# A hybrid attention and expert kernel: a unit's gated values in two parts in place of three

## The chip, the cores and the metric

The kernel runs on one core of one Trainium2 chip. The metric is the device time of one execution in microseconds, lower is better. The median of the runs shown is 1078.14 us (two runs, 1077.91 to 1078.38).

## The reference

A sequence of 2048 tokens of 128 values goes through four steps, each with a layer norm ahead and a residual added: causal attention without projections, a mixture of experts, full attention with projections, and the same mixture of experts again. The change lies in the mixture of experts, which runs twice:

```python
logits = xf @ router_w.T
scores = softmax(logits)
topk_scores, topk_ids = top_k(scores, 2)
topk_scores = topk_scores / topk_scores.sum(-1, keepdims=True)
cw = (one_hot(topk_ids, 8) * topk_scores[..., None]).sum(1)
for wg, wu, wd, w in experts:            # 8 experts, 128 -> 512 -> 128
    h = silu(xf @ wg) * (xf @ wu)
    out = out + w[:, None] * (h @ wd)
```

## The kernel before

The kernel is written engine by engine, each with its own program and waits on semaphores; within an engine the order is that of the code. Attention runs ahead of each mixture of experts; while it runs, the tokens of finished blocks are routed and scattered to a buffer in memory (slot_rows) in which the tokens of an expert lie together. The experts' stage (ffn) then works in units of 256 tokens of one expert. The number of units depends on the routing, so the loops run over a count that is read from memory.

The hidden width of 512 is four chunks of 128 (FCH = 4). Chunk f has its own PSUM bank f, with the gate product of 256 columns in its first half and the up product in its second. The table FF_PARTS (L39) says which chunks go together as a part, and PARTS is its length. For each unit:

- TensorE (ffn_products) forms the gate and up products, six matmuls per chunk (L1511 to L1513: three terms of a split product for each of gate and up). Ahead of part k it waits until the part's products of the unit before have been read; behind it it signals "gu". Then come turn_tokens(u + 1) (L1501), two transposes of the next unit's gathered tokens, and the down products (L1520), for each part k behind a wait until that part's hidden values stand in hT. One down matmul in the code is two instructions in the profile, 16 per unit. The next unit's gate products wait until its turned tokens have been copied ("zc").
- ScalarE (ffn_act) applies silu to the gate half of the chunks of a part in one instruction (L782), PSUM to sg.
- VectorE (ffn_vector) multiplies sg by the up half of the same part in one instruction (L1204), which gives hT and signals "h". Behind the first part it takes two fields of the next unit's rows (take_fields, L1176) and copies the row numbers of the unit after it (next_rows, L1193), both of which POOL waits for. Behind the last part come copy_tokens (L1180, L1182: the turned tokens of the next unit, in two terms), then the wait for down ("dn") and for the stores of the unit before ("sc"), then row_out (L1214), the two weighted products y (L1216), and move_fields (L1189).
- POOL (move_rows) gathers the unit two ahead with an indirect DMA (L659) as soon as zg is free and its row numbers are there, then stores the two halves of y with indirect DMAs (L673) to choice_rows.

SP loads the stored rows back when all stores of a stage have landed.

Of the kernel before, what the change touches and what calls it, by code (L numbers as in the profile page):

```python
# [35 lines left out]
ROW = Z0 + D  # L36
NO_ROW = TOP_K * N_TOK
FCH = FF // P
FF_PARTS = ((0, FCH - 2), (FCH - 2, FCH - 1), (FCH - 1, FCH))  # L39
PARTS = len(FF_PARTS)  # L40
LN_EPS = 1e-5
SCALE = float(HD) ** -0.5
# [93 lines left out]
def hybrid_kernel(nc, x_in, w_qkv, w_proj, b_proj, router_w, w_gate, w_up, w_down, out):  # L136
# [13 lines left out]
    with ExitStack() as ctx:  # L150
# [559 lines left out]
        def _(act):  # L710
# [61 lines left out]
            def ffn_act(n):  # L772
# [5 lines left out]
                with act.Fori(0, units) as u:  # L778
                    for k in range(PARTS):
                        act.wait_ge(s["gu"], u * PARTS + k + 1)  # L780
                        fs = slice(*FF_PARTS[k])
                        act.activation(sg[:, fs, :], ps[:, fs, 0:UNIT], ACT.Silu).then_inc(s["sl"], 1)  # L782
# [21 lines left out]
        def _(dve):  # L804
# [359 lines left out]
            def ffn_vector(n):  # L1164
# [35 lines left out]
                with dve.Fori(0, units) as u:  # L1200
                    for k in range(PARTS):
                        dve.wait_ge(s["sl"], u * PARTS + k + 1)
                        fs = slice(*FF_PARTS[k])
                        dve.tensor_tensor(hT[:, fs, :], sg[:, fs, :], ps[:, fs, UNIT:2 * UNIT], ALU.mult).then_inc(s["h"], 1)  # L1204
# [70 lines left out]
        def _(pe):  # L1275
# [215 lines left out]
            def ffn_products(n):  # L1491
# [12 lines left out]
                def gate_up(u, e, k):  # L1504

                    pe.wait_ge(s["h"], u * PARTS + k + 1)
                    for f in range(*FF_PARTS[k]):
                        fs = slice(P * f, P * (f + 1))
# [7 lines left out]
                def down(u, e, k):  # L1516
                    pe.wait_ge(s["h"], u * PARTS + k + PARTS + 1)
                    for f in range(*FF_PARTS[k]):
                        for j in range(2):
# [63 lines left out]
```

## Time and profile before

| | |
|---|---|
| median of the runs | 1078.14 us |
| the profiled execution's time | 1080.84 us |
| its span, first to last instruction | 1078.6 us |
| mean granted clock of TensorE | 0.949 |
| busy share of TensorE, VectorE, ScalarE, POOL | 87%, 64%, 76%, 24% |

The span goes through attention (to about 300 us), the first experts' stage (323 to 432), projections and split (to about 475), the second attention (to about 940), the second experts' stage (965 to 1064), and the last loads, sums and stores. The rows further down are from the trace of this execution. Times are microseconds from its start, where a mean is not marked as nanoseconds. PE is TensorE's matmuls, PEld its weight loads, DVE VectorE, ACT ScalarE. An arrow reads "written <- read" between tiles; in brackets stands how long the engine was idle just before, and what released it. Tiles that share storage carry one name: sg, hT, y and zg are views of "ring". Successive matmuls overlap, so the distance of two starts, and not the duration of one, is their price.

### The profile page before, as it was taken

How to read it: one execution, taken by the hardware profiler on the slowest of the kernel's cores; microseconds unless marked ns; L12 is line 12 of the kernel's file. 1: busy time of each engine (PE TensorE's matmuls, PEld its weight loads, DVE VectorE, ACT ScalarE, POOL GpSimd, SP SyncE). 2: the span in 40 equal slices, each digit the busy share in tenths (PEclk: the TensorE clock that was granted, in tenths of full speed). 3: DMA queues.
4: the chain of work that ended last, by engine and by line, in shares of the span. 5: the costliest groups of instructions: out<-in, count | busy, mean ns of one | idle time of the engine just before them, and what ended most of it. 6: DMA issues, size and time to landing. Idle time of an engine off the chain costs nothing.

```text
span 1078.6 us, 20234 instructions
## 1 busy us (share of the span) xinstructions
PE 933.5 (87%) x7039; PEld 383.5 (36%) x7039; DVE 692.5 (64%) x1845; ACT 818.2 (76%) x1028; POOL 262.7 (24%) x366
## 2 busy tenths in 40 slices
PE   2999999999719998669999999999999999629992
PEld 1222222222219997322222222222222222229992
DVE  7263523565535665478998778877887788336654
ACT  2899999999604454179999999999999999315541
POOL 1432451133234555000100012000300040035552
PEclk9999999999959999789999999999999999859996
DMA  7979721643201111379000000000000031101114
GB/s 197 228 218 284 220 74 50 221 131 89 75 29 45 50 55 47 103 238 166 9 9 8 10 11 26 9 2 1 22 1 2 1 99 40 39 31 49 55 50 136
DMA packets 77210, 84.33 MB, mean 78 GB/s; under 512 B 7583, under 2 KB 65288, under 8 KB 77064
## 3 DMA queue, kind: packets, MB, share of 16 engines
q1 hardware_dynamic: 65240, 59.03, 19.7%
q0 software_dynamic: 10848, 23.23, 7.2%
q8 instruction: 50, 0.82, 0.3%
q10 hardware_dynamic: 1040, 0.98, 0.3%
q14 instruction: 32, 0.26, 0.1%
HBM read 38.72 MB, written 44.30 MB: 77 GB/s over the span
## 4 chain that ended last, share of the span: by engine, by line
PE 63%; DVE 12%; ACT 12%; issue 5%; DMA 5%; POOL 2%; SPq 0%; ACTq 0%; DVEq 0%; POOLq 0%
PE ps L1408 25%; PE ps L1376 18%; ACT ring L769 11%; PE ps L1520 5%; PE ps L1511 3%; PE ps L1512 3%; PE ps L1513 3%; DMA choice_rows<-ring,row_out 2%; POOL slot_rows L634 1%; PE ps L1416 1%; PE ps L1501 1%; DMA ring<-slot_rows,row_in 1%; PE ps L1290 1%; DVE temps L996 1%; PE ps L1437 1%
## 5 line engine op out<-in xcount | busy, mean ns | idle before, releaser
L769 ACT ACTIVATE ring<-ps 128x1024 f32<-128x1024 f32 (+3 forms) x832 | 696.8, 1047 | 24.0 <-PE ps L1376 23.4
L1408 PE MATMUL ps<-ring,vs 128*32 128x512 f32 (+3 forms) x3328 | 438.4, 583 | 0.0
L1376 PE MATMUL ps<-qa,ka 51*128 51x512 bf16 (+4 forms) x1664 | 284.6, 376 | 26.9 <-ACT ring L769 8.5
L1376 PEld LDWEIGHTS ps<-qa,ka 51*128 51x128 bf16 (+1 forms) x1664 | 72.6, 93 | 424.1 <-ACT ring L769 396.0
L782 ACT ACTIVATE ring<-ps 128x256 f32<-128x256 f32 (+1 forms) x114 | 52.0, 456 | 121.3 <-PE ps L1513 117.5
L1408 PEld LDWEIGHTS ps<-ring,vs 128*32 128x32 f32 x3328 | 69.7, 108 | 118.1 <-issue 102.3
L996 DVE TENSOR_SCALAR temps<-ps 128x512 f32<-128x512 f32 x78 | 53.5, 686 | 71.8 <-PE ps L1376 71.7
L550 POOL TENSOR_SCALAR_AFFINE_SELECT ring<-ring 128x256 f32<-128x256 f32 x128 | 51.7, 410 | 177.2 <-ACT ring L769 175.6
L1511 PE MATMUL ps<-zgT,w_lower 128*128 128x256 f32 x304 | 90.7, 298 | 2.1 <-DVE zgT L1182 2.1
L673 POOL DMA_INDIRECT choice_rows<-ring,row_out x76 | 74.3, 978 | 73.8 <-DVE ring L1216 61.9
L1512 PE MATMUL ps<-zgT,upper 128*128 128x256 f32 x304 | 87.2, 287 | 0.0
L1513 PE MATMUL ps<-zgT,upper 128*128 128x256 f32 x304 | 86.5, 284 | 0.0
L1520 PE MATMUL ps<-wd,ring 128*128 128x128 f32 x608 | 75.0, 276 | 1.7 <-DVE ring L1204 1.7
L1520 PEld LDWEIGHTS ps<-wd,ring 128*128 128x128 f32 x608 | 70.8, 192 | 2.5 <-DVE ring L1204 2.4
L1204 DVE TENSOR_TENSOR ring<-ring,ps 128x256 f32<-128x256 f32 (+1 forms) x114 | 56.0, 507 | 23.5 <-ACT ring L782 22.1
L634 POOL DMA_INDIRECT slot_rows<-zx,slot_row x32 | 33.8, 1056 | 145.5 <-DVE z_second L1114 137.7
L943 DVE COPY out_room<-ps 128x512 f32<-128x512 f32 x32 | 22.0, 687 | 64.0 <-PE ps L1408 64.0
L1511 PEld LDWEIGHTS ps<-zgT,w_lower 128*128 128x128 f32 x304 | 58.9, 194 | 2.9 <-issue 2.9
L1030 DVE SCALAR_TENSOR_TENSOR ring<-temps 128x512 f32<-128x512 f32 x78 | 54.0, 692 | 8.2
L1512 PEld LDWEIGHTS ps<-zgT,upper 128*128 128x128 f32 x304 | 59.1, 195 | 0.0
L1513 PEld LDWEIGHTS ps<-zgT,upper 128*128 128x128 f32 x304 | 58.8, 193 | 0.0
L782 ACT ACT_TABLE_LOAD x38 | 48.8, 1283 | 10.0 <-DVE bounds L1144 9.3
(173 smaller groups left out, 853.7 us busy)
## 6 DMA issues: line engine op xcount, KB each, us to landing
slot_rows<-pad_rows SPq DMA_DIRECT2D x6, 2730.0 KB, 20.8
upper<-upper_weights POOLq DMA_DIRECT2D x16, 512.0 KB, 4.9
qa<-score_rows SPq DMA_DIRECT2D x62, 96.0 KB
ka<-score_rows SPq DMA_DIRECT2D x16, 288.0 KB, 5.7
upper_weights<-temps SPq DMA_DIRECT2D x16, 256.0 KB, 2.0
ring<-choice_rows SPq DMA_DIRECT2D x16, 256.0 KB, 4.9
score_rows<-zT SPq DMA_DIRECT2D x7, 384.0 KB, 3.3
score_rows<-ring SPq DMA_DIRECT2D x6, 384.0 KB, 3.0
```

What stands on the lines that cost most here:

```text
L673: pool.indirect_dma_start(choice_dram[n], bass.IndirectOffsetOnAxis(ap=row_out[:, j:j + 1], axis=0), y[:, j, :], None).then_inc(s["sc"], 16)
L769: act.activation(probs[pr][:, st % depth, 0:heads, 0:w], ps[:, 2 * slot:2 * slot + heads, 0:w], ACT.Exp, scale=SCALE).then_inc(s["ex"], 1)
L782: act.activation(sg[:, fs, :], ps[:, fs, 0:UNIT], ACT.Silu).then_inc(s["sl"], 1)
L996: dve.tensor_scalar(a, ps[:, 2 * ((2 * st + 1) % SLOTS) + 1, :], SCALE * LOG2E, EXP_LOW, ALU.mult, ALU.max).then_inc(s["cl"], 1)
L1030: dve.scalar_tensor_tensor(out=probs[1][:, st % RING1, 1, :], in0=y, scalar=EXP_B, in1=a, op0=ALU.add, op1=ALU.mult).then_inc(s["dx"], 1)
L1204: dve.tensor_tensor(hT[:, fs, :], sg[:, fs, :], ps[:, fs, UNIT:2 * UNIT], ALU.mult).then_inc(s["h"], 1)
L1376: ins = pe.matmul(ps[:, 2 * slot + jj, 0:w], ka[rows, i, pr, P * t:P * (t + 1)], qa[rows, q % Q_RING, pr, BLK - w:BLK], start=True, stop=True)
L1408: ins = pe.matmul(ps[32 * h:32 * (h + 1), 6 + q % 2, BLK - w:BLK], vs[:, t, c0:c0 + 32], probs[pr][:, st % (RING0, RING1)[pr], j, 0:w], st ...
L1511: pe.matmul(dst, w_lower[:, e, c, fs], zgT[:, 0, :], start=True, stop=False)
L1512: pe.matmul(dst, upper[:, e, c, fs], zgT[:, 1, :], start=False, stop=False)
L1513: ins = pe.matmul(dst, upper[:, e, c, fs], zgT[:, 0, :], start=False, stop=True)
L1520: ins = pe.matmul(ps[:, 5, D * j:D * (j + 1)], hT[:, f, P * j:P * (j + 1)], wd[:, e, f, :], start=f == 0 and j == 0, stop=f == FCH - 1, sk ...
```

## The change

FF_PARTS has two entries in place of three: chunks 0 to 2, and chunk 3. PARTS, the waits and signals counted with it, and the loops of the three engines follow from the table.

```diff
 FCH = FF // P
-FF_PARTS = ((0, FCH - 2), (FCH - 2, FCH - 1), (FCH - 1, FCH))
+FF_PARTS = ((0, FCH - 1), (FCH - 1, FCH))
 PARTS = len(FF_PARTS)
```

Per unit there is one silu over 3 x 256 columns and one over 256, where there were one over 2 x 256 and two over 256; the products on VectorE likewise. The first "gu" signal comes behind the third chunk instead of the second. The first group of down products covers three chunks and waits for the first part's hidden values. take_fields and next_rows keep their place behind the first part's product. The matmuls, their order, the gathers and the stores are the same.

## Rows read from the trace of the kernel before

**Rows 1.** Windows of two stretches: start:end, length, then busy us (instructions), PEclk, DMA share, GB/s

```profile
330.00:420.00 90.00, 88.37 (x741) 85.87 (x740) 55.76 (x194) 46.13 (x71) 50.69 (x53) 1.00 0.18 52
458.00:463.00 5.00, 3.43 (x17) 2.08 (x17) 3.69 (x10) 3.28 (x6) 0.00 (x0) 1.00 0.04 14
```

**Rows 2.** Waits in 329.9:421.8: who waited <- for whom: total us, times, longest us

```profile
ACT ring L782 <- PE ps L1513: 41.8, 36, 3.3
...
DVE row_out L1214 <- DMA choice_rows<-ring,row_out: 24.7, 17, 2.9
...
PEld ps L1501 <- DMA ring<-slot_rows,row_in: 2.2, 8, 0.6
```

**Rows 3.** Timeline of TensorE, unit at 354.49: start us, us, line, operation, count [idle before]

```profile
354.49 0.38 PE L1511 MATMUL ps<-zgT,w_lower 128*128 128x256 f32 x1
...
356.61 0.27 PE L1513 MATMUL ps<-zgT,upper 128*128 128x256 f32 x1
...
357.51 0.44 PE L1501 MATMUL ps<-ident,ring 128*128 128x128 f32 x2
357.79 0.28 PE L1520 MATMUL ps<-wd,ring 128*128 128x128 f32 x1
```

**Rows 4.** Timeline of ScalarE, the same unit

```profile
356.22 1.08 ACT L782 ACTIVATE ring<-ps 128x512 f32<-128x512 f32 x2 [1.81 <-PE ps L1513]
```

**Rows 5.** Groups by line and shape in 323:420: busy us, mean ns | idle before

```profile
L782 ACT ACTIVATE ring<-ps 128x256 f32<-128x256 f32 x38 | 14.6, 385 | 8.6 <-PE ps L1513 6.8
L1204 DVE TENSOR_TENSOR ring<-ring,ps 128x256 f32<-128x256 f32 x36 | 14.1, 417 | 0.6 <-ACT ring L782 0.3
L1204 DVE TENSOR_TENSOR ring<-ring,ps 128x512 f32<-128x512 f32 x19 | 13.1, 688 | 10.0 <-ACT ring L782 9.8 <-issue 0.2
L782 ACT ACTIVATE ring<-ps 128x512 f32<-128x512 f32 x19 | 11.4, 599 | 51.7 <-PE ps L1513 51.7
```

**Rows 6.** Timeline of VectorE, the same unit

```profile
355.63 0.17 DVE L1214 CAST row_out<-current 128x2 uint32<-128x2 f32 x1 [1.27 <-DMA choice_rows<-ring,row_out]
...
356.85 0.69 DVE L1204 TENSOR_TENSOR ring<-ring,ps 128x512 f32<-128x512 f32 x1 [0.28 <-ACT ring L782]
```

**Rows 7.** Timeline of VectorE, row_out four units earlier

```profile
335.48 0.17 DVE L1214 CAST row_out<-current 128x2 uint32<-128x2 f32 x1 [0.74 <-DMA choice_rows<-ring,row_out]
```

**Rows 8.** Timeline of VectorE, a late product in the unit at 359.49

```profile
363.36 0.69 DVE L1204 TENSOR_TENSOR ring<-ring,ps 128x512 f32<-128x512 f32 x1 [0.23 <-issue]
```

**Rows 9.** Timeline of TensorE, the same unit and the start of the next

```profile
364.11 2.05 PE L1520 MATMUL ps<-wd,ring 128*128 128x128 f32 x16 [0.68 <-DVE ring L1204]
365.91 0.36 PE L1511 MATMUL ps<-zgT,w_lower 128*128 128x256 f32 x1
```

**Rows 10.** Timeline of TensorE, second and last unit starts of both stages

```profile
329.96 0.38 PE L1511 MATMUL ps<-zgT,w_lower 128*128 128x256 f32 x1
...
421.82 0.36 PE L1511 MATMUL ps<-zgT,w_lower 128*128 128x256 f32 x1
...
971.54 0.38 PE L1511 MATMUL ps<-zgT,w_lower 128*128 128x256 f32 x1
...
1053.61 0.36 PE L1511 MATMUL ps<-zgT,w_lower 128*128 128x256 f32 x1
```

**Rows 11.** Timeline of POOL, one gather

```profile
354.65 0.99 POOL L659 DMA_INDIRECT ring<-slot_rows,row_in  x1 [0.30 <-issue]
```

**Rows 12.** Timeline of TensorE, 18th matmul of the first unit of all

```profile
327.17 0.28 PE L1513 MATMUL ps<-zgT,upper 128*128 128x256 f32 x1
```

**Rows 13.** Timeline of ScalarE, third chunk of the second stage's first unit

```profile
969.08 0.39 ACT L782 ACTIVATE ring<-ps 128x256 f32<-128x256 f32 x1 [0.58 <-PE ps L1513]
```

**Rows 14.** Timeline of VectorE, row_out of the first unit and of both last units

```profile
330.38 0.17 DVE L1214 CAST row_out<-current 128x2 uint32<-128x2 f32 x1 [0.55 <-PE ps L1520]
...
428.11 0.17 DVE L1214 CAST row_out<-current 128x2 uint32<-128x2 f32 x1 [1.47 <-DMA choice_rows<-ring,row_out]
...
1059.83 0.17 DVE L1214 CAST row_out<-current 128x2 uint32<-128x2 f32 x1 [1.43 <-DMA choice_rows<-ring,row_out]
```

## The prediction, recorded before the change ran

> **What bounds the kernel now.** I read the page's busy shares and slices first, to find the two expert stages, then the windows over the first of them, its waits, the timeline of one unit engine by engine, and the groups by shape for durations.
>
> The windows show that TensorE is the bound of this stage: it is busy 88.37 us of 90.00 at the full granted clock, against 55.76 for VectorE and 46.13 for ScalarE [rows 1]. The waits agree: ScalarE waits 41.8 us for the gate and up products (L1513), while the gathered tokens hold TensorE up by only 2.2 us in 18 units [rows 2]. So one unit should be read on TensorE. The unit that starts at 354.49 issues its 18th matmul (three chunks, six each) at 356.61, the transposes of the next unit at 357.51 and the first down product at 357.79 [rows 3]. In that time the two-chunk silu starts at 356.22 (the next one follows it at 356.92: two end at 357.30, the second lasts 0.385) [rows 4, 5], and its VectorE product runs from 356.85 to 357.54 [rows 6]. The hidden vector chain therefore ends 0.25 us before the first down product is issued. This narrow cushion is what the change touches.
>
> A second loop runs close behind. VectorE's row_out copy (L1214) waits 24.7 us in this stage for the stores of the unit before to land [rows 2]; its starts at 335.48 and 355.63 lie four units apart [rows 6, 7], 5.04 us per unit. When it falls behind, it delays the product queued after it on VectorE: one such product ran 363.36 to 364.05 [rows 8], and TensorE, then idle for 0.68 us, started down at 364.11 and the next unit at 365.91 [rows 9]. This row gives two prices: 0.06 us from product to down, and 1.80 us from first down to next unit.
>
> From first to last unit start of each stage, the periods are (421.82 - 329.96) / 18 = 5.10 us and (1053.61 - 971.54) / 16 = 5.13 us [rows 10]. With the first unit of each and the last one counted, the stages have 20 and 18 units.
>
> **The change part by part.** All three engines take their loops from FF_PARTS, so the matmuls stay the same in number and order. Per unit, one ACTIVATE and one VectorE product disappear, as do one wait and signal on each side; chunk 2 moves into the first instruction of either kind. The first signal to ScalarE moves from the 12th to the 18th matmul.
>
> *The wider forms.* The trace of before has no 128x768 form. It has silu at 0.385 us for 256 elements and 0.599 for 512, the product at 0.417 and 0.688 [rows 5]. The step is 0.214 and 0.271 us per 256 elements; a further step gives 0.81 and 0.96 us. An upper bound is two separate instructions, 0.599 + 0.385 = 0.98 and 0.688 + 0.417 = 1.11. A lower bound is the price of the 512 form. I take the step, since element work should repeat and the saved fixed cost is already in it.
>
> *The new path of a unit.* The 18th matmul ends at 356.61 + 0.27 = 356.88 [rows 3]. Silu starts 0.04 us later, as the second one did at 356.92 [rows 4, 5], and ends at 357.73. The product follows 0.03 us later, as 356.82 to 356.85 in this unit [rows 4 to 6], and lasts until 358.72. Down starts at 358.78 instead of 357.79: TensorE, which had its transposes out at 357.51, now stands still for most of a microsecond in every unit. The next unit starts 1.80 us after down [rows 9], at 360.58. The new period is 360.58 - 354.49 = 6.09 us.
>
> *What is behind the stall.* The fourth chunk's silu is done meanwhile and its product follows at once, until 358.72 + 0.42 = 359.14 [rows 5], while the first 12 of the 16 down instructions (three quarters of 1.80 us) run until about 360.1; no second stall. The next unit's two token copies stand behind that product on VectorE; at the price of a 256-column product, 0.42 us each, they end near 360.0, before 360.58. take_fields and next_rows move behind the later product, and with them the gather two units ahead on POOL. That gather began at 354.65 and took 0.99 us to issue [rows 11], and its tokens were there for the transposes at 357.51 [rows 3], so 1.9 us after the issue's end covers it. In the changed kernel it can't start before the wide product's end at 358.72; a whole microsecond later, at 359.7, it would have landed near 362.6; the transposes that need it come at 357.51 + 6.09 = 363.6. That leaves 1.0 us. The store loop of 5.04 us has a microsecond to spare under 6.09 us, so late stores that delayed units before are absorbed; this is why I compare with measured mean periods and not with an undisturbed unit.
>
> *The sum.* 18 periods: 18 x 6.09 - 91.86 = 17.76 us; 16 periods: 16 x 6.09 - 82.07 = 15.37 us [rows 10]. First units: in the first stage the 18th matmul ends at 327.17 + 0.28 = 327.45 [rows 12]; adding 0.04 + 0.81 + 0.03 + 0.96 + 0.06 + 1.80 gives the next unit at 331.15 instead of 329.96, +1.19 us. In the second stage the third chunk's silu started at 969.08 [rows 13]; by the same steps the next unit comes at 972.74 instead of 971.54, +1.20. Last units: row_out, freed from the stores, follows the time of a next unit by 0.42 us, as 330.38 followed 329.96 [rows 10, 14]; from the last unit's start that is 6.51 us against 428.11 - 421.82 = 6.29 and 1059.83 - 1053.61 = 6.22 [rows 10, 14], +0.22 and +0.29. Total 17.76 + 15.37 + 1.19 + 1.20 + 0.22 + 0.29 = 36.0 us. The profiled execution had a span of 1078.6 us and a time of 1080.84, 2.2 us around it; that is 2.7 us over the median of the runs, 1078.14. On the median the sum is 1114.2 us, on such a profiled run 1116.8.
>
> **Where the Trainium skill says otherwise.** The rows price a merged instruction 0.17 us (silu) and 0.15 us (product) below two single ones [rows 5]. The Trainium skill (VectorE: DVE Perf Modes, "The TRN2 errata") says that VectorE and ScalarE operations from SBUF pay a fixed latency each, and advises wide tiles so that it is paid rarely. By that advice alone the sum would be a gain, 38 x 0.32 = 12 us; by the rows it is a loss of 36, because the saved work lay beside TensorE.
>
> **The rivals.**
> 1. *Merging pays.* The two instructions saved per unit come off the path: 38 x 0.32 = 12 us, 1066 us. It speaks for it that the vector chain precedes each down product; against it that this chain had 0.25 us in hand. It decides only if the wide product ends by about 357.73, 0.99 us sooner than my 358.72; silu and product of 768 would have to take 0.8 us together, when those of 512 take 1.29 [rows 5]. Even at the price of the 512 forms the period would be 5.61 us and the time 36 - 38 x 0.48 = 18 us above, 1096 us.
> 2. *The clock falls.* With a pause in every unit, TensorE could lose its full clock. Then 18 matmuls in 2.12 us [rows 3] and down's 1.80 us [rows 9] take twice as long at 1.2 GHz, 3.9 us a unit; over half of 38 units that is 74 us, 1188 us. Against it: a stretch in which TensorE was busy only 3.43 of 5.00 us ran at a granted clock of 1.00 [rows 1], and 5.1 of 6.09 us is more. The Trainium skill (TensorE: Matmul & The Clock Gate, "A second HAM failure mode") tells of a kernel whose frequent short pauses between groups of matmuls made the clock swing; the row above bears that out for no pause of this size.
> 3. *Late gathers.* POOL's gather, now behind the later product, lands after the transposes need it. This needs a landing 1.0 us later than above, and another 0.8 us before it passes the stall itself. Waits for gathers before were 0.6 us at the longest in the first stage [rows 2]; five landings each 1 us past that cushion give +5, 1119 us.
>
> **How the numbers follow.** The stall at 1114 us: 88 in 100, with its own range 1106 to 1126. Below, 0.2 us per unit (38 x 0.2 = 8) for the modelled end of matmuls and the signal delays; above, the wide forms at two instructions' price, 0.17 + 0.15 per unit, +12. Late gathers 4 in 100, inside that range. The clock 3 in 100, merging pays or the 512 price 5 in 100; both outside, so the range stays 1106 to 1126. Within 2% is about what a measurement here can tell from no change, up to 1099.7 us: only rival 1 and the 512 price lie there. Faster 0.01, same 0.04, slower 0.95.
>
> **What would show it.** In the profile after: groups of 38 silus at 128x768 near 0.81 us and 38 products near 0.96; idle time of TensorE ahead of L1520, released by the product of L1204, near 1 us per unit; unit starts 6.09 us apart; row_out released by TensorE and no longer by the stores; granted clock 1.00 through the stages; nothing new in the attention stages. I am wrong if down starts within 0.3 us of its transposes, if periods scatter (stores or gathers late), or if time is lost outside the two expert stages.

## The result and the profile after

The changed kernel takes 1116.19 us (median of two runs, 1114.92 to 1117.46) against 1078.14: a ratio of 1.0349, with an interval of 1.0324 to 1.0374. The profiled execution took 1114.92 us, its span 1112.6 us, 34.0 us longer than the span of before.

The first experts' stage, as a window (columns as in [rows 1]):

```profile
331.20:440.00 108.80, 91.70 (x755) 87.26 (x754) 54.24 (x179) 42.79 (x54) 52.79 (x54) 1.00 0.15 44
```

TensorE is busy 91.70 us of 108.80, 84%, where it was 98% [rows 1]. The granted clock is 1.00 throughout. The waits in the same stage, from the second unit's start to the last one's, say where its idle time comes from:

```profile
ACT ring L782 <- PE ps L1513: 66.1, 18, 3.7
...
DVE row_out L1214 <- PE ps L1520: 19.1, 18, 1.1
PE ps L1520 <- DVE ring L1204: 16.9, 18, 1.0
...
PEld ps L1501 <- DMA ring<-slot_rows,row_in: 0.4, 1, 0.4
```

Once in each of the 18 units TensorE now waits for the product of L1204 ahead of its down products: 16.9 us in all. Row_out waits for TensorE and no longer for the stores, and the gathered tokens hold TensorE up by 0.4 us instead of 2.2 [rows 2]. One unit shows the new order. TensorE:

```profile
354.81 0.36 PE L1511 MATMUL ps<-zgT,w_lower 128*128 128x256 f32 x1
...
356.90 0.28 PE L1513 MATMUL ps<-zgT,upper 128*128 128x256 f32 x1
...
357.73 0.38 PE L1501 MATMUL ps<-ident,ring 128*128 128x128 f32 x2
359.07 2.05 PE L1520 MATMUL ps<-wd,ring 128*128 128x128 f32 x16 [0.96 <-DVE ring L1204]
360.88 0.36 PE L1511 MATMUL ps<-zgT,w_lower 128*128 128x256 f32 x1
```

The 18th matmul ends at 357.18, the transposes are out at 357.73, and down begins at 359.07, after 0.96 us of idling. In the unit of [rows 3] it began 3.30 us after the unit's start, here 4.26. The next unit starts at 360.88. ScalarE, the same unit (the wide silu and the narrow one merged in one row):

```profile
357.21 1.09 ACT L782 ACTIVATE ring<-ps 128x768 f32<-128x768 f32 x2 [3.67 <-PE ps L1513]
```

VectorE, the same unit:

```profile
358.06 0.95 DVE L1204 TENSOR_TENSOR ring<-ring,ps 128x768 f32<-128x768 f32 x1 [1.84 <-ACT ring L782]
...
361.33 0.17 DVE L1214 CAST row_out<-current 128x2 uint32<-128x2 f32 x1 [1.06 <-PE ps L1520]
```

The product starts as soon as the wide silu is through and ends at 359.01; down follows 0.06 us later. The price of the two wide forms, which the trace of before did not have, in the groups by shape of the stage:

```profile
L1204 DVE TENSOR_TENSOR ring<-ring,ps 128x768 f32<-128x768 f32 x20 | 19.1, 955 | 39.8 <-ACT ring L782 39.8
L782 ACT ACTIVATE ring<-ps 128x768 f32<-128x768 f32 x20 | 16.2, 812 | 86.4 <-PE ps L1513 86.4
```

0.812 and 0.955 us, against 0.599 and 0.688 for 512 columns [rows 5]. The unit starts that answer to [rows 10]:

```profile
330.52 0.37 PE L1511 MATMUL ps<-zgT,w_lower 128*128 128x256 f32 x1
...
439.74 0.36 PE L1511 MATMUL ps<-zgT,w_lower 128*128 128x256 f32 x1
...
990.24 0.36 PE L1511 MATMUL ps<-zgT,w_lower 128*128 128x256 f32 x1
...
1087.31 0.36 PE L1511 MATMUL ps<-zgT,w_lower 128*128 128x256 f32 x1
```

(439.74 - 330.52) / 18 = 6.07 us and (1087.31 - 990.24) / 16 = 6.07 us, where it was 5.10 and 5.13. The single periods lie between 6.06 and 6.09 us; before they lay between 4.88 and 6.87. Row_out waits for down in all of them, and for a store in none.

### The profile page after: what moved, and what is told of

The parts are those of the page before. It is cut to its first block, busy times and chain, and to the rows that moved or that the text cites. A ratio compares the mean times of both kernels' runs of the same rounds, so it can differ in the third digit from the quotient of the medians.

```text
span 1112.6 us, 20006 instructions
## 1 busy us (share of the span) xinstructions
PE 936.7 (84%) x7039; PEld 383.5 (34%) x7039; DVE 688.3 (62%) x1807; ACT 808.2 (73%) x990; POOL 260.1 (23%) x366
## 4 chain that ended last, share of the span: by engine, by line
PE 60%; DVE 15%; ACT 13%; issue 4%; DMA 4%; POOL 2%; SPq 1%; ACTq 0%; POOLq 0%; DVEq 0%
PE ps L1408 23%; PE ps L1376 16%; ACT ring L769 10%; PE ps L1520 7%; DVE ring L1204 3%; ACT ring L782 3%; PE ps L1511 3%; PE ps L1513 3%; PE ps L1512 3%; DMA qa<-score_rows 2%; POOL slot_rows L634 1%; PE ps L1416 1%; DVE temps L996 1%; PE ps L1290 1%; DVE temps L1005 1%
## 5 line engine op out<-in xcount | busy, mean ns | idle before, releaser
L782 ACT ACTIVATE ring<-ps 128x768 f32<-128x768 f32 x76 | 41.9, 598 | 165.8 <-PE ps L1513 165.8
L1520 PE MATMUL ps<-wd,ring 128*128 128x128 f32 x608 | 78.0, 281 | 34.6 <-DVE ring L1204 34.6
L1204 DVE TENSOR_TENSOR ring<-ring,ps 128x768 f32<-128x768 f32 x76 | 51.9, 682 | 76.0 <-ACT ring L782 76.0
L1005 DVE SCALAR_TENSOR_TENSOR temps<-temps 128x512 f32<-128x512 f32 x78 | 55.1, 707 | 2.7
```

Of the source, the lines that this page charges most:

```text
L1005: dve.scalar_tensor_tensor(out=f, in0=y, scalar=-EXP_ROUND, in1=a, op0=ALU.add, op1=ALU.subtract).then_inc(s["ch"], 1)
L1520: ins = pe.matmul(ps[:, 5, D * j:D * (j + 1)], hT[:, f, P * j:P * (j + 1)], wd[:, e, f, :], start=f == 0 and j == 0, stop=f == FCH - 1, sk ...
```

## The experiments

All of them were measured beside the kernel before, on one chip each; ratios are to that kernel. The path theory says: the period of a unit is the time from its start to the end of the last silu of the first group, plus that group's product, plus the down products and the restart of the next unit. Its rivals are that a single link carries the whole loss (the late signal, or the wide product with its wide down group), and that the number or shape of instructions decides. For the first three kernels, the one table is split into three, so that TensorE's signal, the silu and the product with its down group can be cut apart:

```diff
-FF_PARTS = ((0, FCH - 2), (FCH - 2, FCH - 1), (FCH - 1, FCH))
-PARTS = len(FF_PARTS)
+GATE_PARTS = ((0, 3), (3, 4))
+SILU_PARTS = ((0, 2), (2, 3), (3, 4))
+PROD_PARTS = ((0, 2), (2, 3), (3, 4))
+NG, NS, NP = len(GATE_PARTS), len(SILU_PARTS), len(PROD_PARTS)
...
-                        act.wait_ge(s["gu"], u * PARTS + k + 1)
-                        fs = slice(*FF_PARTS[k])
+                        act.wait_ge(s["gu"], u * NG + upto(GATE_PARTS, SILU_PARTS[k][1]))
+                        fs = slice(*SILU_PARTS[k])
```

upto(parts, end) is the number of parts up to the one that holds chunk end - 1; the waits of VectorE and TensorE are written the same way. The fence below each expectation holds the starts of the second and the last unit of the first stage on TensorE's timeline, 18 periods apart; line numbers shift with the edits.

**Only the signal late (late_signal).** The tables are those of the diff above: the signal of the change, the silu and products of before.

> Only the signal of TensorE is moved behind the third chunk; silu, product and down keep their three parts. Path theory: silu of two chunks starts 0.70 us later than before and TensorE has a cushion of about 0.2 us, so the period is 5.59 us and the time about 1098 us. Late signal as the whole cause: 1116. Width of the instructions as the whole cause: 1078.

```profile
329.95 0.36 PE L1519 MATMUL ps<-zgT,w_lower 128*128 128x256 f32 x1
...
430.54 0.36 PE L1519 MATMUL ps<-zgT,w_lower 128*128 128x256 f32 x1
```

The period is 5.59 us, the time 1097.69 us, the ratio 1.0181 (1.0161 to 1.0202). The signal alone carries about half of the loss, and neither rival's number is met.

**Signal and silu as in the change, product narrow (narrow_product).**

```diff
+GATE_PARTS = ((0, 3), (3, 4))
+SILU_PARTS = ((0, 3), (3, 4))
+PROD_PARTS = ((0, 2), (2, 3), (3, 4))
```

> Signals and silu in the two parts of the change, product and down in the three parts of before. Path theory: the first product takes 0.69 us in place of 0.96, the period is 5.81 us, the time 1116 - 38 x 0.26 = 1106 us. Late signal alone: 1116. Wide product and wide down group alone: 1078.

```profile
330.32 0.36 PE L1519 MATMUL ps<-zgT,w_lower 128*128 128x256 f32 x1
...
434.71 0.37 PE L1519 MATMUL ps<-zgT,w_lower 128*128 128x256 f32 x1
```

The period is 5.80 us, the time 1106.07 us, the ratio 1.0256 (1.0235 to 1.0277). So the wide silu adds 0.21 us to the unit of late_signal, as much as it is longer than the 512 form, and the wide product adds 0.27 us more, up to the 6.07 us of the changed kernel.

**Silu as before, product wide (early_silu).**

```diff
+GATE_PARTS = ((0, 2), (2, 3), (3, 4))
+SILU_PARTS = ((0, 2), (2, 3), (3, 4))
+PROD_PARTS = ((0, 3), (3, 4))
```

> Silu and its signals as in the kernel before (three instructions), product and down in the two parts of the change. Path theory (the period of a unit is the time to the last silu of the first part, plus its product, plus 1.87 us): the product can start when the 256-column silu of chunk 2 ends, 0.41 us sooner than after the change, so the period is 5.66 us and the time 1116 - 38 x 0.41 = 1100 us. If the whole loss lay in the late first signal: 1078. If it lay in the wide product and the wide down group alone: 1116.

```profile
329.72 0.36 PE L1519 MATMUL ps<-zgT,w_lower 128*128 128x256 f32 x1
...
431.28 0.36 PE L1519 MATMUL ps<-zgT,w_lower 128*128 128x256 f32 x1
```

The period is 5.64 us, the time 1099.25 us, the ratio 1.0195 (1.0174 to 1.0215). The same wide product, behind a last silu of 256 columns and not 768, costs 0.43 us less per unit: 0.812 - 0.385. In this run stores landed late within the stage. The waits, as above (row_out is L1222 in this kernel):

```profile
DVE row_out L1222 <- PE ps L1528: 15.9, 15, 1.1
...
PE ps L1528 <- DVE ring L1212: 9.0, 17, 0.5
...
DVE row_out L1222 <- DMA choice_rows<-ring,row_out: 3.4, 2, 2.0
```

One of the two waits for stores lasted 2.0 us, about one more than the usual wait for down (15.9 / 15 = 1.06), yet the unit starts stay 5.63 to 5.66 us apart. VectorE, from that row_out to its next product:

```profile
359.35 0.17 DVE L1222 CAST row_out<-current 128x2 uint32<-128x2 f32 x1 [2.02 <-DMA choice_rows<-ring,row_out]
...
360.76 0.95 DVE L1212 TENSOR_TENSOR ring<-ring,ps 128x768 f32<-128x768 f32 x1 [0.46 <-ACT ring L790]
```

After the late row_out VectorE still waits 0.46 us for the silu of its next product, where that wait is 1.3 us on average in this stretch (22.8 us in 17 units). The late store is taken in there; TensorE's pauses ahead of down are 9.0 / 17 = 0.53 us on average and 0.52 to 0.54 us one by one, so none of them grew or shrank.

**As many parts as after, cut elsewhere (two_two and one_three).**

```diff
-FF_PARTS = ((0, FCH - 2), (FCH - 2, FCH - 1), (FCH - 1, FCH))
+FF_PARTS = ((0, 2), (2, 4))
```

> Two parts of two chunks each: as many instructions as after the change. Path theory: the first part is in time as before, the second part's product ends about 4.45 us after the unit's start while the first eight down instructions are through at about 4.1; a stall of 0.4 us, a period near 5.4 us, 1091 us. If the number of parts decided: 1116.

```profile
330.40 0.37 PE L1511 MATMUL ps<-zgT,w_lower 128*128 128x256 f32 x1
...
427.88 0.37 PE L1511 MATMUL ps<-zgT,w_lower 128*128 128x256 f32 x1
```

5.42 us a unit, 1091.6 us, ratio 1.0129 (1.0108 to 1.0151). In its second stage one gather landed late: the weight load of the transposes waited 1.33 us for it, and that unit took 6.20 us. TensorE's usual pause in this kernel, 0.26 us, is too short to take such a landing in.

```diff
-FF_PARTS = ((0, FCH - 2), (FCH - 2, FCH - 1), (FCH - 1, FCH))
+FF_PARTS = ((0, 1), (1, 4))
```

> Two parts of one chunk and three: the same instruction shapes and counts as after the change, in the other order. Path theory: the wide silu starts behind the 24th matmul, its product ends 4.93 us after the unit's start, then 12 down instructions of 1.35 us follow: period 6.34 us, 1116 + 38 x 0.27 = 1126 us. If only number and shape of the instructions counted: 1116.

```profile
329.81 0.37 PE L1511 MATMUL ps<-zgT,w_lower 128*128 128x256 f32 x1
...
443.95 0.36 PE L1511 MATMUL ps<-zgT,w_lower 128*128 128x256 f32 x1
```

6.34 us a unit, 1124.98 us, ratio 1.0428 (1.0406 to 1.045). This kernel has the changed kernel's instruction shapes and counts exactly. What costs 9 us more is the place of the wide pair: it stands behind the 24th matmul, with twelve of sixteen down products still to come.

**More parts (four).**

```diff
-FF_PARTS = ((0, FCH - 2), (FCH - 2, FCH - 1), (FCH - 1, FCH))
+FF_PARTS = ((0, 1), (1, 2), (2, 3), (3, 4))
```

> Four parts of one chunk, one silu and one product more per unit than before. Path theory: down's first group is ready sooner still, TensorE does not wait for products; the store loop stays, with 0.27 us more cushion: 1076, between 1073 and 1080. If the fixed cost of instructions counted, 38 x 0.32 = 12 us more: 1090.

```profile
330.15 0.36 PE L1511 MATMUL ps<-zgT,w_lower 128*128 128x256 f32 x1
...
420.45 0.38 PE L1511 MATMUL ps<-zgT,w_lower 128*128 128x256 f32 x1
```

1078.66 us, ratio 1.0001 (0.9989 to 1.0014): no difference. The period is 5.02 us in this stage. One more silu and one more product a unit cost nothing that can be measured, and the greater cushion gains nothing that can be measured: the store loop stays as the wait that ends last for row_out:

```profile
DVE row_out L1214 <- DMA choice_rows<-ring,row_out: 15.9, 18, 1.1
```

**The store loop of before (y_halves).** The weighted products y are signalled half by half, so that the first of the two stores does not wait for the second product. PE's and VectorE's waits for y count two per unit.

```diff
-                    pool.wait_ge(s["y"], u + 2)
-                    pool.sem_inc(s_begun, 1)
                     for j in range(2):
+                        pool.wait_ge(s["y"], u * 2 + 3 + j)
+                        pool.sem_inc(s_begun, 1)
...
-                        ins = dve.tensor_scalar(y[:, j, :], ps[:, 5, D * j:D * (j + 1)], current[:, j, 0:1], None, ALU.mult)
-                    ins.then_inc(s["y"], 1)
+                        dve.tensor_scalar(y[:, j, :], ps[:, 5, D * j:D * (j + 1)], current[:, j, 0:1], None, ALU.mult).then_inc(s["y"], 1)
```

> The kernel before, with the weighted products y signalled half by half, so that POOL's first store starts behind the first half. Store-loop theory (the 5.10 and 5.13 us of before are set by the loop row_out, y, two stores, landing, of 5.04 us, and TensorE's own work is 4.90 us): the loop becomes about 4.78 us, the period about 4.91, the time about 1071 us. If something else sets these periods: 1078.

```profile
329.43 0.38 PE L1510 MATMUL ps<-zgT,w_lower 128*128 128x256 f32 x1
...
418.94 0.38 PE L1510 MATMUL ps<-zgT,w_lower 128*128 128x256 f32 x1
```

Row_out on VectorE, two rows three units apart:

```profile
334.78 0.17 DVE L1214 CAST row_out<-current 128x2 uint32<-128x2 f32 x1 [0.59 <-DMA choice_rows<-ring,row_out]
...
349.50 0.17 DVE L1214 CAST row_out<-current 128x2 uint32<-128x2 f32 x1 [0.57 <-DMA choice_rows<-ring,row_out]
```

Row_out now keeps step with TensorE, (349.50 - 334.78) / 3 = 4.91 us against 5.04 before [rows 6, 7]. The mean period of the stage is 4.97 us instead of 5.10; the median of the single periods is 4.91. Two late stores, for which row_out waited 1.81 and 2.17 us, stretch single periods to 5.33 and 5.70 us in this stage; in the second stage two late gathers do the same (5.42 and 5.20 us). (4.97 - 4.91) x 34 = 2.0 us is most of what the time, 1073.56 us with a ratio of 0.9948 (0.9931 to 0.9965), lies above the expected 1071. That the loop by itself would take 4.78 us is not shown, only that it no longer lags. So the store loop set most of what the mean period of the kernel before had above 4.91 us, and this version is faster than both kernels. The transposes' waits for gathered tokens, 2.2 us in 18 units before [rows 2], are gone from this stage too; how much of the gain came by way of them, these runs do not separate.

**The same edit on the changed kernel (after_y_halves), and the changed kernel again (after_again).**

> The same edit on the changed kernel. Path theory: the store loop has a microsecond to spare under 6.07 us, so only the last store of each stage starts sooner, 1116 less about 0.5 us. If the store loop still took part: 1110 or less.

> The changed kernel once more, on the chip of the other run: 1116, and 6.07 us a unit. If y by halves gains in it beyond the last store of a stage, it must lie over the 1113.9 of that version by more than 0.5 us.

The unit starts of after_y_halves:

```profile
330.15 0.36 PE L1510 MATMUL ps<-zgT,w_lower 128*128 128x256 f32 x1
...
439.37 0.36 PE L1510 MATMUL ps<-zgT,w_lower 128*128 128x256 f32 x1
```

(439.37 - 330.15) / 18 = 6.07 us, and 6.07 us in after_again too: the store loop has no part in the changed kernel's period. The times are 1113.86 us (1113.68 to 1114.14) and 1115.29 us (1114.45 to 1118.22), the ratios 1.0324 (1.0303 to 1.0345) and 1.0342 (1.0316 to 1.0368). These intervals overlap, so whether the edit saves half a microsecond there or more stays undecided.

**Both together (y_halves_four).**

> Four parts of one chunk with y signalled by halves. Path theory: the store loop is already under TensorE's 4.91 us a unit, so the finer parts add only cushion for late stores; TensorE waited for products 0.8 us in all with y by halves alone, so 1073 less up to 1 us. If the two more instructions per unit cost on the path: 1085.

1074.65 us, ratio 0.996 (0.9947 to 0.9973), not below y_halves alone, and above the 1072 to 1073 that was expected; the two intervals overlap. TensorE still waited 0.8 us in all for products, as with y by halves alone, and single periods up to 5.79 us remain, each beside a late gather or a late store. Four parts add nothing that can be measured.

## Why the prediction was right

*The path of a unit.* The forecast period was 6.09 us, the measured one 6.07. Each link lies where it was put, seen from the start of the unit: end of the 18th matmul 2.39 and 2.37 us, product's end 4.23 and 4.20, first down 4.29 and 4.26, next unit 6.09 and 6.07. The wide forms were extrapolated to 0.81 and 0.96 us and took 0.812 and 0.955; the range's upper bound, the price of two instructions, was not needed. That these links add up is shown by late_signal, narrow_product and the changed kernel, which put them on one by one: 5.59, 5.80 and 6.07 us.

*What is behind the stall.* No second stall came. POOL's gather, which the prediction placed a microsecond behind the wide product, started 1.05 us behind its end at 359.01:

```profile
360.06 0.98 POOL L659 DMA_INDIRECT ring<-slot_rows,row_in  x1 [1.07 <-DVE row_in L1193]
```

Its tokens were late once in the first stage, by 0.4 us, and once in the second, by 0.6 us: these landings used up the 1.0 us that the prediction had left. They stayed inside the pause. In the unit at 366.94 TensorE then waited 0.57 us for the product, where it waits 0.96 otherwise, and the period was 6.07 us.

*The sum.* Forecast: 36.0 us. In the profiled execution: 109.22 - 91.86 = 17.36 us (17.76) for the first stage's periods, 97.07 - 82.07 = 15.00 (15.37) for the second's. For the first units, these are the starts of after and then of before:

```profile
323.01 0.57 PE L1511 MATMUL ps<-zgT,w_lower 128*128 128x256 f32 x1 [1.06 <-DVE zgT L1182]
...
982.34 0.58 PE L1511 MATMUL ps<-zgT,w_lower 128*128 128x256 f32 x1 [1.06 <-DVE zgT L1182]
```

```profile
323.44 0.58 PE L1511 MATMUL ps<-zgT,w_lower 128*128 128x256 f32 x1 [1.06 <-DVE zgT L1182]
...
964.94 0.58 PE L1511 MATMUL ps<-zgT,w_lower 128*128 128x256 f32 x1 [1.06 <-DVE zgT L1182]
```

In the first stage, the first unit took 330.52 - 323.01 = 7.51 us against 6.52, +0.99 (forecast +1.19); in the second stage 990.24 - 982.34 = 7.90 against 6.60, +1.30 (+1.20). The path itself took what was forecast: 330.52 - 326.82 = 3.70 us from the end of the 18th matmul (326.54 + 0.28) in the first stage, and 990.24 - 986.58 = 3.66 us from the start of the wide silu in the second. The 0.20 us less and the 0.10 us more lie ahead of it, where the clock differs: the starts of two matmuls lie 0.21 us apart while the granted clock is 0.50 and 0.12 us apart at 1.00. The first units as windows, of after and then of before (the third figure from the end is the granted clock):

```profile
323.01:330.52 7.51, 6.55 (x42) 6.31 (x43) 2.18 (x6) 2.38 (x3) 1.58 (x2) 0.79 0.07 20
982.34:990.24 7.90, 7.72 (x42) 7.32 (x43) 2.17 (x6) 2.48 (x3) 1.61 (x2) 0.62 0.08 20
```

```profile
323.44:329.96 6.52, 6.52 (x42) 6.52 (x43) 2.43 (x7) 2.65 (x4) 1.50 (x2) 0.72 0.09 23
964.94:971.54 6.60, 6.60 (x42) 6.60 (x43) 2.44 (x7) 2.65 (x4) 1.53 (x2) 0.71 0.08 24
```

In both kernels TensorE starts a stage at the lower granted clock, 0.50 (1.2 GHz), and reaches 1.00 within the first unit, but not at the same point. The sign "granted clock 1.00 through the stages" therefore holds only from the second unit on. The forecast kept the point of before; that the two errors have opposite signs and half cancel is luck. In after_y_halves and after_again first units took 7.39 to 7.90 us. Row_out of the last units:

```profile
446.26 0.17 DVE L1214 CAST row_out<-current 128x2 uint32<-128x2 f32 x1 [1.06 <-PE ps L1520]
...
1093.82 0.17 DVE L1214 CAST row_out<-current 128x2 uint32<-128x2 f32 x1 [1.06 <-PE ps L1520]
```

446.26 - 439.74 = 6.52 and 1093.82 - 1087.31 = 6.51 us, +0.23 and +0.29 (+0.22 and +0.29). Together 35.2 us. The span grew by 34.0; the 1.2 us between are outside the units (the first stage began 0.43 us sooner, and the stretch between the stages was 0.75 us shorter), which no experiment pursued. The forecast overrated the periods by 0.02 us each, 0.8 us in all. The median came out 2 us above the forecast 1114, with the two runs 2.5 us apart. In after_again the medians of the changed kernel and of the kernel before it lie 1115.29 - 1078.88 = 36.4 us apart.

*The rivals.* Merging does not pay: two_two and one_three have as many instructions as the changed kernel and differ by 33 us, and four has more than the kernel before and takes the same time. This also answers the advice on wide tiles that the prediction took from the Trainium skill (VectorE: DVE Perf Modes, "The TRN2 errata"): the saved fixed cost is real, since the wide product took 0.955 us where two single ones take 1.1 [rows 5], but it was saved beside the path and the wait for the wider piece was added on it. The clock did not fall once it was up: 1.00 over 108.80 us with a pause of about a microsecond in every unit, and 1.00 over the periods of the second stage (990.3 to 1087.3). The swing of the clock that the Trainium skill reports for frequent short pauses (TensorE: Matmul & The Clock Gate, "A second HAM failure mode") is thus not seen at this size of pause. Late gathers stayed inside the pause.

*The comparison with mean periods.* The prediction held that the kernel before was paced by its stores and not by TensorE alone, and that the change would free it from them. The runs bear out both: y_halves brings the kernel before to 4.97 us a unit, and leaves the changed kernel's 6.07 as they are.

## What to carry to other kernels

Where a matmul engine hands pieces through two other engines and takes them back, the first piece's size sets the latency that its own work must cover; count the cushion between the returned piece and the instruction that needs it (0.25 us here) before merging pieces. Wider instructions saved nothing here, where ScalarE and VectorE were not the bound; they cost 0.21 us (silu) and 0.27 us (product) per unit, beside 0.49 us (5.59 against the mean 5.10) for the later signal. When the stage's mean period lies above that of its undisturbed units, look for the loop that lags (here the stores), and signal its first half sooner.

## What was not expected

The changed kernel is slower but far more regular: its single periods differ by 0.03 us, those of the kernel before by 2.0 us. Late landings had not gone. A late store (one wait of 2.0 us in early_silu) is taken in where VectorE waits for a silu anyway, and a late gather where TensorE pauses for the product, as long as the pause is longer than the delay.
